# Cross-attention and FP4 feed-forward: fourteen unrolled attention batches written as a loop of seven trips

## What was changed

Batches 1 to 14 of attention are no longer written out one by one. Each engine gets a hardware loop of seven trips whose body is two batches, `2 * i + 1` and `2 * i + 2`. Batch 0, batch 15 and the tail stay written out. In the loop `b` is a register expression, so the targets of the waits and the offsets of the transfers that depend on the batch are computed while the kernel runs. `reached` leaves out a wait whose target is a number of 0 or less and keeps every wait whose target is an expression. The order of the units and their instructions of work are the same.

```diff
         body(0, batch_units(True, False), list(v_end), list(m_end))
-        for b in range(1, batches - 1):
-            body(b, batch_units(False, False), list(v_end), list(m_end))
+        with engine.Fori(0, (batches - 2) // 2) as i:
+            body(2 * i + 1, batch_units(False, False), list(v_end), list(m_end))
+            body(2 * i + 2, batch_units(False, False), list(v_end), list(m_end))
         v_last = [("v", 0, 1, KT - 2), ("v", 0, 1, KT - 1)]
         body(batches - 1, batch_units(False, True), list(v_end), list(m_end))
```

## The program it belongs to

```python
x = x + xattn(layernorm(x), ctx, ctx, Wq, bq, Wk, bk, Wv, bv, Wo, bo)   # 16 heads of 32
x = x + ffn(layernorm(x), w_gate, w_up, w_down)

# xattn
scores = jnp.einsum('bhqd,bhkd->bhqk', qh, kh) / math.sqrt(D_K)
attn = jax.nn.softmax(scores, axis=-1)
out = jnp.einsum('bhqk,bhkd->bhqd', attn, vh)
return out.transpose(0, 2, 1, 3).reshape(B, -1, D_MODEL) @ Wo.T + bo

# ffn: every operand of fp4_linear is rounded to FP4 in blocks of 16
gate = fp4_linear(x, w_gate)
y = fp4_linear(x, w_up)
return fp4_linear(jax.nn.silu(gate) * y, w_down)
```

## Where the time went without the edit

| | |
|---|---|
| median of 3 runs | 2322.52 us (2320.77 to 2324.84) |
| profiled execution, its own time | 2322.52 us |
| its span in the trace | 2320.7 us, 44790 instructions |
| TensorE matmuls busy | 2203.9 us (95%) |
| VectorE busy | 1788.3 us (77%) |
| ScalarE busy | 843.7 us (36%) |
| GpSimd busy | 198.6 us (9%) |
| instruction transfers, queues q8 and q14 | 119 and 54 packets, 1.95 and 0.44 MB |

### Profiler output for the unedited kernel

The page is one execution under the profiler, slowest core; times in us unless marked ns, Lnnn a source line. Parts: engine busy times, 40 slices in busy tenths (PEclk is TensorE's granted clock), DMA queues, the critical chain, the costliest instruction groups (busy, mean ns, idle before and its releaser), DMA issues. The chain is left out here.

```text
span 2320.7 us, 44790 instructions
## 1 busy us (share of the span) xinstructions
PE 2203.9 (95%) x17444; PEld 1867.6 (80%) x17444; DVE 1788.3 (77%) x3107; ACT 843.7 (36%) x1677; POOL 198.6 (9%) x226
## 2 busy tenths in 40 slices
PE   5999999999999999999999999975999999999998
PEld 4788888888888888888888888844788888888886
DVE  4777777777767776777777767746999999999986
ACT  4444454454444444444445444433111111111111
POOL 1010111110101101111111011100000000000000
PEclk9999999999999999999999999987999999999999
DMA  5343434434344344343443443333000100100000
GB/s 159 99 114 93 121 89 117 124 82 129 94 107 118 93 119 114 90 124 86 121 121 89 126 115 89 93 100 119 28 27 27 41 27 28 40 27 32 32 19 28
DMA packets 124013, 197.26 MB, mean 85 GB/s; under 512 B 29776, under 2 KB 72272, under 8 KB 121280
## 3 DMA queue, kind: packets, MB, share of 16 engines
q1 hardware_dynamic: 123840, 194.86, 30.4%
HBM read 75.67 MB, written 23.33 MB: 43 GB/s over the span
## 5 line engine op out<-in xcount | busy, mean ns | idle before, releaser
L611 DVE TENSOR_REDUCE row_max<-max_bank 112x1 f32<-112x376 f32 (+1 forms) x1024 | 521.7, 540 | 307.0 <-PE max_bank L470 302.2
L536 ACT ACTIVATE probs<-score_bank 125x448 f32<-125x448 f32 x768 | 403.0, 542 | 291.7 <-PE score_bank L485 282.8
L470 PE MATMUL max_bank<-k_high,q_masked 128*112 128x376 f32 (+1 forms) x1024 | 314.3, 352 | 25.2 <-DVE row_max L611 20.9
L485 PE MATMUL score_bank<-qstack,kstack 100*128 100x224 f32 x1536 | 300.3, 280 | 4.1 <-ACT probs L536 2.2
L485 PEld LDWEIGHTS score_bank<-qstack,kstack 100*128 100x128 f32 x1536 | 263.6, 190 | 33.3 <-issue 26.2
L1145 ACT ACTIVATE f_act_gate<-gate_bank 128x512 f32<-128x512 f32 (+1 forms) x84 | 47.3, 563 | 515.8 <-PE up_bank L1100 515.8
L500 PE MATMUL pv_bank<-probs,values 125*32 125x224 f32 x3072 | 221.5, 360 | 9.1 <-ACT probs L536 9.1
L1100 PE MATMUL gate_bank<-ffn_gate_hi,f_xqt 128*128 128x512 f32 (+1 forms) x672 | 218.3, 386 | 8.1 <-DVE f_xqt L1206 8.1
L444 PE MATMUL proj_bank<-wv_hi,ctx_hi 128*128 128x256 f32 x768 | 221.2, 288 | 4.3 <-DVE wo_lo L690 4.3
L470 PEld LDWEIGHTS max_bank<-k_high,q_masked 128*112 128x112 f32 x1024 | 161.8, 177 | 73.1 <-DVE row_max L611 41.6
L444 PE MATMUL proj_bank<-wv_hi,ctx_lo 128*128 128x256 f32 x768 | 217.0, 283 | 0.0
(11 more groups left out here) (121 smaller groups left out, 4164.7 us busy)
## 6 DMA issues: line engine op xcount, KB each, us to landing
kstack<-k_high SPq DMA_DIRECT2D x512, 93.8 KB, 2.2
ctx_raw<-in_ctx SPq DMA_DIRECT2D x16, 1500.0 KB, 7.3
kstack<-k_low SPq DMA_DIRECT2D x256, 93.8 KB, 2.2
qstack<-q_part SPq DMA_DIRECT2D x768, 28.0 KB, 1.9
ffn_quant<-fw_share SPq DMA_DIRECT2D x48, 176.0 KB, 1.9
fw_raw<-ffn_quant SPq DMA_DIRECT2D x33, 256.0 KB, 4.1
xn<-in_x SPq DMA_DIRECT2D x16, 448.0 KB, 9.2
res<-in_x SPq DMA_DIRECT2D x16, 448.0 KB, 3.9
```

Source lines behind the costliest of these rows:

```text
L470: nc.tensor.matmul(out[0:QH, 0:hi - lo], q_masked[t % 2][:, j, half * QH:(half + 1) * QH], k_part[t % 2][0][:, lo:hi], start=True, stop=Tr ...
L485: last = nc.tensor.matmul(score_bank[j % 2][:, k * SQ:(k + 1) * SQ], kstack[t % 2][0:STK, j, kt * KW:kt * KW + P], qstack[t % 2][:, j, :], ...
L536: nc.scalar.activation(probs[p][:, j, :, :], score_bank[j % 2][0:KW, 0:2 * SQ].rearrange("p (k q) -> p k q", k=2), ACT.Exp, scale=float(DK ...
L611: nc.vector.tensor_reduce(row_max[:, half, j, kh:kh + 1], mbank[0:QH, 0:KSPLIT[kh + 1] - KSPLIT[kh]], AX.X, ALU.max).then_inc(max_reduced, 1)
```

## Forecast, written ahead of the run

The prediction took TensorE's nearly full matmul stream as the bound in attention. Register targets (28 to 56 us) and six jumps (6 to 18 us) summed to 34 to 74 us, taken as 46: 2,368 us, range 2,332 to 2,425 us.

## Timing with the edit

The kernel now needs 0.52% more time.

The kernel with the loop takes 2335.09 us (median of 6 runs, 2331.75 to 2346.21), the kernel before, beside it, 2324.52 us (6 runs, 2320.77 to 2327.16). The ratio is 1.0052, 95% interval 1.0032 to 1.0073, so it is slower by some 12 us (7 to 17 us by the interval; the medians differ by 10.6 us). The direction was the predicted one and the time lies inside the range, near its lower end, but the predicted loss of 46 us is almost four times the measured one.

What follows compares the result with a forecast made beforehand.

Steps and rivals of the forecast that it cites:

- The step that TensorE sets the time: In the rolled-up stretch TensorE's matmuls fill 1,272.79 of 1,300 us, only 27 us idle, so delays are paid almost whole.
- The term for the jumps: At the loop's six jumps back, TensorE's body start is fetched again: 1 to 3 us each, 6 to 18 us.
- The term for the register targets: TensorE's 2,800 waits in 14 batches compute targets from the loop register: 10 to 20 ns exposed each, 28 to 56 us.
- the strongest argument for the other side: Rolled feed-forward loop keeps TensorE fully busy; if attention hides instructions likewise, 2,322 us stays (within 0.2%: chance 0.06).

## Review

### Why the prediction was right in direction and wrong in size

Attention's batches 1 to 14, written out before, became a loop of seven trips of two batches, and the kernel became slower by some 12 us (ratio 1.0052, 1.0032 to 1.0073), from about 2,324 to 2,335 us; 46 us had been forecast, with a chance of 0.90 for slower.

**The main cause: the six jumps back over a body that has to be fetched again.** In the trace TensorE's branch at the end of a trip takes 3.4 to 4.7 us, a 16 KB packet of code lands within each of the six, and when the array has worked off its backlog it stands, 12.5 us in six pauses. The time goes with the number of jumps and not with the work: one jump (two trips of seven batches) 4.2 us over before, six 12 us, thirteen (fourteen trips of one batch) 27 us, which is some 1.9 us for each jump more. Where a body stays in the engine there is no pause: the feed-forward loop's branch on TensorE takes 0.21 us. The Trainium skill says the same ("Runtime: NRT & Kernel Launch", Instruction fetch mechanics): a branch to code outside the held pages has to fetch that page before it can go on. The traces agree, with 3.4 to 4.7 us against 0.21 us.

**The step that TensorE sets the time, so that any delay of it is paid almost whole: right in the main.** Its matmuls were 98% busy in attention, 27.2 us of 1,300 idle, and with the change 39.4 us. But a pause can take the place of another wait: with TensorE alone looping, six pauses of 11.7 us in all raised the idle time by 6.1 us in the one execution traced, as VectorE caught up meanwhile and the waits for its maxima fell from 18.6 to 13.0 us.

**The term for the jumps, 6 to 18 us for six: right in size.** Measured 12.5 us of pauses, and 12 us in the time. It was found from the code queue: 97 packets in 1,300 us of written-out batches, none in 400 us of the feed-forward loop. But it named TensorE's jumps alone, and the other engines' cost time too. With TensorE alone looping the kernel lost 8 us (ratio 1.0035), with all engines but TensorE 8 us too (1.0034): VectorE's pause of 2.79 us behind its own jump had TensorE wait 1.68 us for a bank. Some 2.5 us of the second 8 us are the register targets (below). Together the pauses lie side by side, and the whole is 12 us and not 16, though the intervals alone would allow the sum. When TensorE was written out and the other engines' body was one batch, they went on 0.2 to 0.3 us behind the branch, and their 13 jumps with all their register targets cost 3 us (ratio 1.0014, 1.0000 to 1.0029).

**The term for the register targets, 28 to 56 us: wrong, and this is almost the whole error.** It put 10 to 20 ns on each of 2,800 waits of TensorE, whose semaphore targets are computed from the loop register instead of being constants. The trace has about 2,100 register instructions for them, 70 us of the sequencer's time at 0.03 us each. With two trips of seven batches TensorE had 2,083 of them and the other engines theirs, and the whole loss was 4.2 us (ratio 1.0018, 1.0007 to 1.0030), of which the one jump's pause is 1.8 us. So all targets together cost 2 to 3 us, at most some 5 by the interval. And in the traces these are not TensorE's: they stand at one place in each batch, where VectorE makes `neg_max` from the row maxima and TensorE waits for it. That wait was 0.08 us with constants on VectorE, whether TensorE's were computed or not, and 0.24 to 0.28 us with VectorE's computed, some 2.5 us over 14 batches. For TensorE's own targets no trace shows a cost.

**Why that term went wrong.** A gap of 0.36 us ahead of a weight load behind the value products, "issue" in the trace, was read as the stream of instructions at its limit. Ahead of the products for the maxima such gaps were 23.3 us in 65 pieces, and they stayed 23.3 us in 63 pieces when the register instructions came in. They were gaps of the weight loads, which overlap the matmuls: the view of the kernel before has no "issue" wait of the matmuls at all. At the jump the sequencer was seen to be 2 us ahead of the array, which is room for dozens of register instructions at 0.03 us. The feed-forward loop had shown the same, TensorE 400.00 of 400 us busy with register targets; the prediction put that as the strongest argument for the other side, and it was right for TensorE's targets and wrong for the jumps, whose long bodies have to be fetched again.

**What stays open.** The 2.5 us for the targets are read from traces; the times allow them and do not prove them. For ScalarE and VectorE a shorter body took the pause and the packets away. That the code fetch is what holds TensorE too rests on the packet within each branch and on the feed-forward loop; no run gave TensorE a body in attention short enough to be kept. In the change's traced execution attention grew by 18.8 us, of which an estimate puts some 5 us on more time at half clock, and how much of the 12 us this is in the other executions is not known. One kernel with a loop of one trip was to take the jumps away alone and could not: its targets came out as constants.

### What to carry to other kernels

Price a loop over written-out work by its taken jumps and by whether the body stays in the engine, and look for instruction packets in the stretch: a loop that moves none jumps for 0.2 us, one whose code streams pays about 2 us a jump on a full engine. Register targets are hidden while the sequencer is ahead of its datapath, so ask whether the matmuls, not their weight loads, wait for "issue"; they show where one engine waits for a result that another makes in two short steps (here 0.2 us a batch). A body short enough for the small engines to keep can still be too long for TensorE, and as each engine has its own stream, the loop can be given to those that keep it.

### What the runs showed of the hardware that was not expected

ScalarE and VectorE hold the pause in another place than TensorE: their branch itself takes 0.045 and 0.056 to 0.067 us, and the next instruction is 2.4 to 3.4 us late with a body of 392 and 581 records, 0.20 to 0.29 us with 197 and 293. The Trainium skill ("Advanced Engine Details and Errata", Control Flow Timing) gives about 51 ns for an unconditional branch and about 108 ns for a compare and branch; the records of the compare and branch here, 45 ns on ScalarE and 56 to 67 ns on VectorE, are nearer to the first, and the measurement decides.

With four jumps of the change's trace a stretch of 3.4 us at half clock (0.51 granted, that is 1.2 GHz) followed the pause, as here behind the fourth:

```profile
core 0: us, PE busy (x) PEld busy (x) DVE busy (x) ACT busy (x) POOL busy (x), PEclk, DMA share, GB/s
905.00:908.30 3.30, 3.30 (x28) 1.83 (x32) 1.00 (x2) 0.54 (x1) 0.00 (x0) 0.51 0.54 108
```

In the five traced kernels with long bodies ten of 32 jumps were followed so, within 1.3 us of the pause's end, and 22 were not, among them all six with TensorE alone looping. Three more such stretches in attention, one of them in the kernel before, came behind other waits of TensorE: one of 2.2 us, or two of 0.7 to 0.9 us within 2 us. So idle time of TensorE can bring time at half clock behind it, and a jump then costs more than its pause; what decides whether it does, no run here shows.
